# Softmax denominators spread by a DMA in place of a matmul, in a windowed-attention kernel

## The chip, the core and the metric

One core of a Trainium2 chip runs the whole program. Its engines work in parallel, each through its own list of instructions in order, and wait for each other by semaphores: TensorE (PE, matrix products into PSUM), VectorE (DVE), ScalarE (ACT), GpSimd (POOL) and SyncE (SP, which issues DMAs). DMAs can be issued from SyncE's, ScalarE's and GpSimd's queues. The metric is the time of one execution in microseconds on the device.

## What is computed

Two layers on an image tensor x of 2 x 96 x 256 x 256, each added to its input after a group norm. The first is attention in overlapping windows with a convolutional MLP behind it; the second is a clustering layer, which the change leaves alone. The reference of the first, cut to what matters:

```python
# 16 x 16 windows at step 14: 19 x 19 = 361 positions in each of 2 images
y = _layernorm(tok, norm1_w, norm1_b)                 # tok: (windows, 256, 96)
q = (y @ wq); k = (y @ wk); v = (y @ wv)              # 4 heads; 16 wide, 16 wide, 24 wide
attn = jax.nn.softmax(einsum('bhnd,bhmd->bhnm', q, k) / sqrt(16), axis=-1)
tok = einsum('bhnm,bhmd->bhnd', attn, v) @ wproj + tok
# windows are added back into the image, overlaps halved, then the MLP:
y = _gelu(_layernorm(tok2, norm2_w, norm2_b) @ fc1_w + fc1_b)        # 192 channels
dw = _gelu(conv 5x5, one filter per channel (y) + dw_b)
tok2 = (y + dw) @ fc2_w + fc2_b + tok2
```

## The kernel before

The program runs in stages, one after the other, with a barrier between: statistics, norm, attention (`stage_attend`), expand (`stage_expand`: the first MLP matrix), depthwise convolution (`stage_conv`), contract, a small affine stage, cluster. Within a stage every engine runs the function `step(t, m, has)` once per step through `pipeline`, which peels the first and last steps and unrolls the rest in a loop (by four in attention). The order of work on an engine is the order in which `step` is written; there is no planner.

**Attention.** A step handles one window position in both images, a "pair" t. A pair passes through the steps: in step t its scores are made, two steps earlier its queries, keys and values, one step later its transposed scores and their exponentials, two steps later the second half of its value product, the denominators and the projection.

- Scores: eight units (`s_unit`, two matmuls each, line 487) go to two PSUM buffers `psS`; unit u waits until VectorE has reduced unit u-2 (`reduce`, line 665, which finds row maxima).
- The maxima are negated, transposed on TensorE (line 524, the first matmul of a step), copied to `nmt` (line 674) and carried into two extra rows of `qs` by a DMA that ScalarE issues (line 595). Transposed scores (`t_unit`, line 497, four units, two buffers `psT`) wait for it.
- ScalarE takes the exponentials into `pr` (line 588, four a step). A value product (`pv`, line 509) sums them with the values into `psO`; each head has 32 rows of `psO`, of which the 25th (row `DV`) is its denominator.
- ScalarE copies `psO` to `os_` (line 605). TensorE multiplies `os_` by the constant `denom`, so that each head's denominator stands in all its 32 rows (line 549, fp32, two passes). ScalarE forms 1/d as Exp(-Ln(d)) into `rcp` (lines 614, 616), VectorE multiplies (line 693), TensorE projects (line 573), ScalarE copies to `pw` (line 623) and GpSimd adds it into the image strip (`gather`, lines 765 to 768).
- Queries and keys (line 535) are split into three bf16 parts: ScalarE casts the first (line 601), VectorE forms `rest` (line 683), ScalarE casts the second from it (line 608), GpSimd subtracts for the third (line 747). SyncE then stacks the parts with twelve DMAs of 64 KB (lines 468, 471).

**Expand, convolution.** Expand stores its result `hidden` to memory with a layout of `(MLP, PH, RS, NS, B * PW)`, that is with the nine strips NS next to the innermost 132 floats; a store then writes pieces of 528 bytes. The convolution loads one channel at a time (`hin`, line 1115; 128 partitions, 4752 contiguous bytes each) and four tables (line 1117), convolves by banded matmuls, takes gelu on ScalarE and adds on VectorE; SyncE stores the sum `z` (line 1123).

Of the kernel before, what the change touches and what calls it, by code (L numbers as in the profile page):

```python
# [18 lines left out]
F32 = mybir.dt.float32  # L19
# [7 lines left out]
P = 128  # L27
# [30 lines left out]
def constants():  # L58
# [11 lines left out]
    denom = np.zeros((P, P), np.float32)  # L70
    for h in range(HEADS):
        denom[h * VW + DV, h * VW:(h + 1) * VW] = 1.0
    onecols = np.zeros((1, P), np.float32)
    onecols[0, DV::VW] = 1.0
# [5 lines left out]
    return dict(c_pairs=pairs, c_fold=fold, c_batch=batch, c_same=same, c_headc=headc, c_first=first, c_ident=ident, c_groups=groups, c_centre=centre, c_mean=mean, c_denom=denom, c_onecols=onecols)  # L80
# [123 lines left out]
def stage_affine(nc, e, gain, shift, tag):  # L204

    NT = HW // T
    with ExitStack() as ctx:
# [31 lines left out]
        @block.tensor  # L239
        def _(pe):  # L240
            pe.wait_ge(done, 2)
            nc.tensor.matmul(pm[:, 0, 0:B], e.groups[:], mv[:, :, 0], start=True, stop=True).then_inc(summed, 1)
            pe.wait_ge(done, 6)
            nc.tensor.matmul(pm[:, 1, 0:B], e.groups[:], spread[:], start=True, stop=True).then_inc(summed, 1)
# [132 lines left out]
def stage_attend(nc, e):  # L377
# [19 lines left out]
    with ExitStack() as ctx:  # L397
# [4 lines left out]
        def sem(name):  # L402
# [37 lines left out]
        t_mm, t_exp, pv_mm, o_sb, d_mm, d_ln, d_rcp, o_n, p_mm, p_sb, acc, fin = (  # L440
            sem(n) for n in ("t_mm", "t_exp", "pv_mm", "o_sb", "d_mm", "d_ln", "d_rcp", "o_n", "p_mm", "p_sb", "acc", "fin"))
# [7 lines left out]
        def _(sp):  # L449
            wsrc = ((w_in[:, 0:QK], a["L0_conv_wq"]), (w_in[:, QK:2 * QK], a["L0_conv_wk"]),  # L450
                    (w_in[:, 2 * QK:], a["L0_conv_wv"]), (denom[:], a["c_denom"]),
# [26 lines left out]
        def _(pe):  # L478
            pe.wait_ge(w_done, 1)
            nc.tensor.matmul(psM[C:C + 1, 0:2 * QK + C], n1b[:], w_in[:], start=True, stop=True).then_inc(w_bias, 1)  # L480
# [34 lines left out]
            def step(t, m, has):  # L515
                n, l, o = (m + 2) % U, (m - 1) % U, (m - 2) % U
                if has(t - 1):

                    if has(t + 1):
                        after(pe, v_sb, 1, t + 1, 1)  # L520
                    if has(t - 3):
                        after(pe, p_sb, 1, t - 3, 1)
# [1320 lines left out]
```

## Time and profile before

| | us |
|---|---|
| median of 3 runs (9728.7 to 9741.0) | 9735.5 |
| the profiled execution | 9715.7 |
| its span, first to last instruction | 9714.1 |
| TensorE busy, whole span | 8491.1 (87%) |
| VectorE busy | 6046.7 (62%) |
| ScalarE busy | 5531.9 (57%) |
| GpSimd busy | 1820.9 (19%) |

Most of the time is attention, from about 719 to 4460 us of the span; expand follows to about 5660, the convolution to about 6530, contract to about 7440, and the cluster stage takes the rest. A busy time counts an instruction from start to end, and matmuls overlap each other, so a busy TensorE is not one at its peak. The name behind an arrow in square brackets is the engine that ended the idle time just before an instruction, as far as semaphores show it.

### The profile page before, as it was taken

How to read it: one execution, taken by the hardware profiler on the slowest of the kernel's cores; microseconds unless marked ns; L12 is line 12 of the kernel's file. 1: busy time of each engine (PE TensorE's matmuls, PEld its weight loads, DVE VectorE, ACT ScalarE, POOL GpSimd, SP SyncE). 2: the span in 40 equal slices, each digit the busy share in tenths (PEclk: the TensorE clock that was granted, in tenths of full speed). 3: DMA queues.
4: the chain of work that ended last, by engine and by line, in shares of the span. 5: the costliest groups of instructions: out<-in, count | busy, mean ns of one | idle time of the engine just before them, and what ended most of it. 6: DMA issues, size and time to landing. Idle time of an engine off the chain costs nothing. (4 is left out here: it accounts for less than half of the span.)

```text
span 9714.1 us, 166508 instructions
## 1 busy us (share of the span) xinstructions
PE 8491.1 (87%) x47619; PEld 4250.7 (44%) x47619; DVE 6046.7 (62%) x11587; ACT 5531.9 (57%) x8674; POOL 1820.9 (19%) x2460
## 2 busy tenths in 40 slices
PE   2979999999999999996888879986766999989998
PEld 1325555555555555552322335542222555545554
DVE  6347777777777777774344446653334777757776
ACT  2976777777777777775888842221112444434444
POOL 0002333333333333332000012223332000000000
PEclk9989999999999999998999999997777999989999
DMA  7653333333333333323888889999997011111110
GB/s 270 201 173 94 115 108 101 103 113 110 102 101 113 114 101 102 109 96 99 197 197 192 197 228 306 307 290 274 285 273 208 26 52 52 39 39 52 52 52 26
DMA packets 1072225, 1376.88 MB, mean 142 GB/s; under 512 B 120994, under 2 KB 892258, under 8 KB 1053346
## 3 DMA queue, kind: packets, MB, share of 16 engines
q1 hardware_dynamic: 1029216, 1263.12, 45.2%
q0 software_dynamic: 30672, 110.12, 4.2%
q10 hardware_dynamic: 12274, 2.96, 0.1%
q8 instruction: 21, 0.34, 0.0%
q14 instruction: 42, 0.34, 0.0%
HBM read 655.98 MB, written 432.93 MB: 112 GB/s over the span
## 5 line engine op out<-in xcount | busy, mean ns | idle before, releaser
L665 DVE TENSOR_REDUCE at_mx<-at_psS 128x2 f32<-128x512 f32 x2888 | 1895.7, 688 | 378.7 <-PE at_psS L487 309.1
L588 ACT ACTIVATE at_pr<-at_psT 128x1024 f32<-128x1024 f32 x1444 | 1439.1, 1022 | 516.6 <-PE at_psT L497 516.6
L487 PE MATMUL at_psS<-at_ks,at_qs 96*128 96x256 bf16 x5776 | 997.9, 274 | 5.4 <-DMA at_ks<-at_parts 3.0
L497 PE MATMUL at_psT<-at_qs,at_ks 98*128 98x256 bf16 x5776 | 873.9, 273 | 97.4 <-DMA at_qs<-at_nmt 97.4
L1263 PE MATMUL ct_ps<-ct_zin,ct_w 96*96 96x512 f32 x1024 | 627.1, 781 | 291.2 <-DVE ct_out L1302 252.4
L1146 PE MATMUL cv_ps<-cv_hin,cv_band 128*128 128x390 f32 x2304 | 779.6, 496 | 87.5 <-POOL cv_band L1134 79.6
L487 PEld LDWEIGHTS at_psS<-at_ks,at_qs 96*128 96x128 bf16 x5776 | 506.5, 98 | 626.9 <-DVE at_mx L665 359.3
L509 PE MATMUL at_psO<-at_pr,at_vs 128*32 128x256 f32 x11552 | 773.0, 385 | 2.1 <-ACT at_pr L588 2.1
L1177 DVE TENSOR_TENSOR cv_z<-cv_d,cv_hin 64x1152 f32<-64x1152 f32 x384 | 539.4, 1405 | 315.5 <-ACT cv_d L1162 309.5
L497 PEld LDWEIGHTS at_psT<-at_qs,at_ks 98*128 98x128 bf16 x5776 | 522.4, 97 | 339.4 <-issue 281.5
L1146 PEld LDWEIGHTS cv_ps<-cv_hin,cv_band 128*128 128x128 f32 x2304 | 427.8, 190 | 439.6 <-POOL cv_band L1134 71.2
L747 POOL TENSOR_TENSOR at_parts<-at_rest,at_parts 128x512 f32 (+1 forms) x361 | 416.5, 1154 | 1082.7 <-ACT at_parts L608 1082.5
L1573 ACT ACTIVATE cl_fsq<-cl_ps_p 128x512 f32<-128x512 f32 x512 | 305.8, 597 | 543.2 <-PE cl_ps_p L1450 543.1
L1450 PE MATMUL cl_ps_p<-cl_g,cl_wft 97*128 97x512 f32 x1024 | 553.7, 624 | 44.8 <-ACT cl_g L1567 44.7
L1162 ACT ACTIVATE cv_d<-cv_ps,cv_bias 128x1170 f32<-128x1170 f32 x192 | 237.4, 1237 | 605.8 <-PE cv_ps L1146 493.6
L1276 ACT ACTIVATE ct_res<-ct_xin,ct_shift,ct_gain 96x1024 f32<-96x1024 f32 x128 | 151.7, 1232 | 755.4 <-DMA ct_ain<-attended 755.4
L1450 PE MATMUL cl_ps_p<-cl_g,cl_wvt 97*128 97x512 f32 x1024 | 577.2, 647 | 0.3
L972 PE MATMUL ex_ph<-ex_yt,ex_w1n 96*96 96x512 f32 x1024 | 516.7, 630 | 59.4 <-ACT ex_hid L1007 59.3
L1134 POOL COPY cv_band<-cv_bandr 128x256 f32<-128x256 f32 x192 | 219.3, 1142 | 1800.5 <-DMA cv_bandr<-taps_padded 1796.0
L1302 DVE TENSOR_TENSOR ct_out<-ct_ps,ct_res 96x512 f32<-96x512 f32 x256 | 159.5, 680 | 583.8 <-DMA x<-ct_out 534.2
L1263 PEld LDWEIGHTS ct_ps<-ct_zin,ct_w 96*96 96x96 f32 x1024 | 214.5, 217 | 703.6 <-issue 430.9
L509 PEld LDWEIGHTS at_psO<-at_pr,at_vs 128*32 128x32 f32 x11552 | 301.3, 109 | 485.1 <-ACT at_pr L588 282.7
(205 smaller groups left out, 14842.4 us busy)
## 6 DMA issues: line engine op xcount, KB each, us to landing
at_qs<-at_parts SPq DMA_DIRECT2D x2166, 64.0 KB, 2.5
at_ks<-at_parts SPq DMA_DIRECT2D x2166, 64.0 KB, 2.5
hidden<-ex_hid SPq DMA_DIRECT2D x144, 792.0 KB, 9.6
cv_hin<-hidden SPq DMA_DIRECT2D x192, 594.0 KB, 4.8
hidden_sum<-cv_z SPq DMA_DIRECT2D x192, 576.0 KB, 4.4
ct_zin<-hidden_sum SPq DMA_DIRECT2D x126, 768.0 KB, 15.7
at_ys<-y_normed POOLq DMA_DIRECT2D x152, 384.0 KB, 5.0
stats_xin<-x SPq DMA_DIRECT2D x24, 2048.0 KB, 7.1
```

Source lines behind the costliest of these rows:

```text
L487: mm = nc.tensor.matmul(psS[:, u % 2, (h % 2) * TOK:(h % 2 + 1) * TOK], qs[0:KQ, m, h, b * TOK + nt * P:b * TOK + nt * P + P], ks[0:KQ, m, ...
L497: mm = nc.tensor.matmul(psT[:, u % 2, h % 2, kt * TOK:(kt + 1) * TOK], ks[0:KM, m, h, b * TOK + kt * P:b * TOK + kt * P + P], qs[0:KM, m, ...
L509: mm = nc.tensor.matmul(psO[h * VW:(h + 1) * VW, b * TOK:(b + 1) * TOK], vs[:, m, b * 2 + kt, h * VW:(h + 1) * VW], pr[:, 2 * b + h // 2, ...
L588: nc.scalar.activation(pr[:, u].rearrange("p h k n -> p h (k n)"), psT[:, u % 2, :, :], ACT.Exp).then_inc(t_exp, 1)
L665: nc.vector.tensor_reduce(mx[:, 2 * hp:2 * hp + 2, b * 2 + nt], psS[:, u % 2, :].rearrange("p (h k) -> p h k", h=2), AX.X, ALU.max).then_i ...
L747: nc.gpsimd.tensor_tensor(part[:, 2, :], rest[:], part[:, 1, :], ALU.subtract).then_inc(qk_lo, 1)
L972: nc.tensor.matmul(ph[:, k % 2, :], w1n[:, k % 2 * C:(k % 2 + 1) * C], yt[:, o, s * T:(s + 1) * T], start=True, stop=True).then_inc(h_mm, 1)
L1146: mm = nc.tensor.matmul(ps[:, m % 2, j, 0:JN * NO].rearrange("p (k b o) -> p (k b) o", k=JN, b=B), band[:, m, sh].rearrange("p s r -> p (s ...
L1177: nc.vector.tensor_tensor(z[rows, m].rearrange("p k b w -> p (k b) w"), d[rows, m % 2].rearrange("p j (q o) -> p (j q) o", o=WB + 1)[:, :, ...
L1263: mm = nc.tensor.matmul(ps[:, s, :], w2[:, k, :], zin[:, m, k, :, s, :], start=(k == 0), stop=(k == G - 1))
L1450: nc.tensor.matmul(ps_p[:, u % 2, :], w[:, f * P:(f + 1) * P], g[:, m, h * T:(h + 1) * T], start=True, stop=True).then_inc(S["p_mm"], 1)
L1573: nc.scalar.activation(fsq[:, m, f, h * T:(h + 1) * T], ps_p[:, u % 2, :], ACT.Square).then_inc(S["f_sq"], 1)
```

## The change

In attention the constant `denom` and its matmul (line 549) are removed. After copying `psO` to `os_`, ScalarE issues a DMA from its own queue that reads the four denominator rows of `os_` and writes each to 32 partitions of a new tile `rb`. Ln, Exp and the multiplication of a pair move to the next step, so projection and everything after it come one step later (`pipeline` drains three steps in place of two, GpSimd's `LAG` goes from 5 to 6). Ln and Exp now stand at the head of ScalarE's step, ahead of the first cast; the multiplication stands on VectorE right after `rest`, ahead of the reductions 3 to 5. The second cast of the split moves from ScalarE to GpSimd. `w_in` shares the space of `pw`.

Elsewhere: `hidden` gets the layout `(MLP, NS, PH, RS, B * PW)`, so that a store of expand writes pieces of 2112 bytes and a load of the convolution reads nine pieces of 528 bytes a partition; the convolution's stores of `z` are issued from ScalarE's queue, one step late; the constant `groups` is loaded in the affine stage in place of the start.

```diff
@@ attention, TensorE
-                    after(pe, d_ln, 1, t)
+                    after(pe, o_sb, 1, t)
-                if has(t - 2):
-                    after(pe, o_sb, 1, t - 2, 1)
-                    nc.tensor.matmul(psO[:], denom[:], os_[:], start=True, stop=True).then_inc(d_mm, 1)
-                if has(t - 2):
-                    after(pe, o_n, 1, t - 2, 1)
+                if has(t - 3):
+                    after(pe, o_n, 1, t - 3, 1)
...
-            pipeline(pe, NP, U, 2, 2, step)
+            pipeline(pe, NP, U, 2, 3, step)
@@ attention, ScalarE
+                if has(t - 3):
+                    after(act, spread, 16, t - 3, 16)
+                    nc.scalar.activation(rb[:], rb[:], ACT.Ln).then_inc(d_ln, 1)
+                    after(act, d_ln, 1, t - 3, 1)
+                    nc.scalar.activation(rb[:], rb[:], ACT.Exp, scale=-1.0).then_inc(d_rcp, 1)
...
                     nc.scalar.copy(os_[:], psO[:]).then_inc(o_sb, 1)
-                if has(t + 2):
-                    after(act, qk_rest, 1, t + 2, 1)
-                    nc.scalar.copy(parts[:, n % 2, 1, :], rest[:]).then_inc(qk_mid, 1)
+                    after(act, o_sb, 1, t - 2, 1)
+                    nc.scalar.dma_start(rb[:], os_[DV::VW, :].unsqueeze(1).to_broadcast([HEADS, VW, T2])).then_inc(spread, 16)
                 if has(t - 1):
                     exp(t - 1, 0)
-                if has(t - 2):
-                    after(act, d_mm, 1, t - 2, 1)
-                    after(act, p_mm, 1, t - 2)
-                    nc.scalar.activation(rcp[:], psO[:], ACT.Ln).then_inc(d_ln, 1)
-                    after(act, d_ln, 1, t - 2, 1)
-                    nc.scalar.activation(rcp[:], rcp[:], ACT.Exp, scale=-1.0).then_inc(d_rcp, 1)
@@ attention, VectorE
+                if has(t - 3):
+                    after(dve, d_rcp, 1, t - 3, 1)
+                    after(dve, p_mm, 1, t - 3)
+                    nc.vector.tensor_tensor(rcp[:], os_[:], rb[:], ALU.mult).then_inc(o_n, 1)
                 if has(t):
                     for u in range(3, 6):
                         reduce(t, u)
-                if has(t - 2):
-                    after(dve, d_rcp, 1, t - 2, 1)
-                    nc.vector.tensor_tensor(rcp[:], os_[:], rcp[:], ALU.mult).then_inc(o_n, 1)
@@ attention, GpSimd
-            LAG = 5
+            LAG = 6
+                after(pool, qk_rest, 1, p, 1)
+                after(pool, qk_lo, 1, p)
+                nc.gpsimd.tensor_copy(part[:, 1, :], rest[:]).then_inc(qk_mid, 1)
@@ expand, stores
-                            sp.dma_start(hid6[g, :, :, r:r + RW, k, :],
-                                         hid[:, o, g].rearrange("c s r b w -> c s r (b w)")).then_inc(stored[o], 16)
+                            sp.dma_start(hid6[g, :, k, :, r * B * PW:(r + RW) * B * PW],
+                                         hid[:, o, g].rearrange("c s r b w -> c s (r b w)")).then_inc(stored[o], 16)
@@ layout of hidden in memory
-    e.hid = dram("hidden", (MLP, PH, RS, NS, B * PW))
+    e.hid = dram("hidden", (MLP, NS, PH, RS, B * PW))
@@ convolution
-                    sp.dma_start(hin[:, m].rearrange("p k b w -> p (k b w)"), hid3[bass.ds(c, 1)].squeeze(0)).then_inc(loaded[m], 16)
+                    sp.dma_start(hin[:, m].rearrange("p k b w -> p k (b w)"), hid3[bass.ds(c, 1)].squeeze(0)).then_inc(loaded[m], 16)
-                    after(sp, added, 2, t)
-                    sp.dma_start(z3[bass.ds(t - 1, 1)].squeeze(0), z[:, o].rearrange("p k b w -> p k (b w)")).then_inc(stored[o], 16)
+                    after(act, added, 2, t)
+                    nc.scalar.dma_start(z3[bass.ds(t - 1, 1)].squeeze(0), z[:, o].rearrange("p k b w -> p k (b w)")).then_inc(stored[o], 16)
```

ScalarE in attention's loop, before: from the DMA of the row maxima (`at_qs<-at_nmt`) to Ln and Exp, which follow the first exp (`at_pr`).

```order
L595 DMA at_qs<-at_nmt 2x16x128 [waits at_nmt_sb]
L96 REGISTER_ALU
L600 ISA [waits at_qk_mm]
L601 CAST at_parts<-at_psM 128x512 [waits at_stacked0]
...
L605 COPY at_os<-at_psO 128x512 [waits at_o_n,at_pv_mm]
L608 CAST at_parts<-at_rest 128x512 [waits at_qk_rest]
...
L588 ACTIVATE at_pr<-at_psT 128x1024 [waits at_pv_mm]
L614 ACTIVATE at_rcp<-at_psO 128x512 [waits at_p_mm,at_d_mm]
L616 ACTIVATE at_rcp<-at_rcp 128x512 [waits at_d_ln]
```

Ln and Exp stood behind the first exp and waited for the matmul (`at_d_mm`). The same place in the changed kernel, to the first exp (its line numbers are some five lower):

```order
L593 DMA at_qs<-at_nmt 2x16x128 [waits at_nmt_sb]
L91 ISA
L596 ACTIVATE at_rb<-at_rb 128x512 [waits at_spread]
L598 ACTIVATE at_rb<-at_rb 128x512 [waits at_d_ln]
L91 REGISTER_ALU
L604 CAST at_parts<-at_psM 128x512 [waits at_stacked2,at_qk_mm]
...
L608 COPY at_os<-at_psO 128x512 [waits at_o_n,at_pv_mm]
L610 DMA at_rb<-at_os 128x1x512 [waits at_o_sb]
...
L91 ISA [waits at_t_mm]
L586 ACTIVATE at_pr<-at_psT 128x1024 [waits at_pv_mm]
```

Ln and Exp have moved ahead of the first cast, the second cast is gone, and the spreading DMA stands between the copy of `os_` and the first exp. VectorE in the middle of the same step, before, from reduction 2 to reduction 3 (`at_mx`):

```order
L665 TENSOR_REDUCE at_mx<-at_psS 128x2 [waits at_s_mm]
L96 REGISTER_ALU
L683 TENSOR_TENSOR at_rest<-at_psM,at_parts 128x512 [waits at_qk_lo,at_qk_hi]
L96 REGISTER_ALU
L665 TENSOR_REDUCE at_mx<-at_psS 128x2 [waits at_s_mm]
```

Reduction 3 followed `rest`. The same stretch of VectorE in the changed kernel:

```order
L660 TENSOR_REDUCE at_mx<-at_psS 128x2 [waits at_s_mm]
L91 REGISTER_ALU
L676 TENSOR_TENSOR at_rest<-at_psM,at_parts 128x512 [waits at_qk_lo,at_qk_hi]
L680 TENSOR_TENSOR at_rcp<-at_os,at_rb 128x512 [waits at_p_mm,at_d_rcp]
L91 REGISTER_ALU
L660 TENSOR_REDUCE at_mx<-at_psS 128x2 [waits at_s_mm]
```

The multiplication (`at_rcp`) has come in between `rest` and reduction 3; it stood behind the copy of the values, ahead of reduction 6.

## Rows read from the trace of the kernel before

**Rows 1.** Busy time by stretch, core 0; stretch, us, engines (count), clock, DMA share, GB/s.
```profile
720.00:4440.00 3720.00, 3559.10 (x28386) 1981.61 (x28386) 2742.08 (x5041) 2631.08 (x3588) 1266.82 (x2158) 1.00 0.33 105
...
4550.00:5660.00 1110.00, 947.69 (x2015) 325.13 (x2013) 439.17 (x495) 978.68 (x1385) 0.00 (x0) 0.96 0.80 190
...
5690.00:6530.00 840.00, 773.79 (x2293) 424.44 (x2291) 539.35 (x384) 237.45 (x192) 218.03 (x190) 1.00 1.00 300
```

**Rows 2.** Attention's opening transpose by source line, then a row of the waits.
```profile
L524 PE MATMUL at_psM<-at_identb,at_nmx x329: 229/229/230, 1010.3 to 4396.6; 128*32 128x128 bf16 x165
...
PE at_psT L497 <- DMA at_qs<-at_nmt: 97.4, 130, 1.7
```

**Rows 3.** Timeline of one attention step: start us, us, engine, line, operation, [idle before].
```profile
2527.18 0.23 PE L524 MATMUL at_psM<-at_identb,at_nmx 128*32 128x128 bf16 x1
...
2527.29 1.02 ACT L588 ACTIVATE at_pr<-at_psT 128x1024 f32<-128x1024 f32 x1 [0.96 <-PE at_psT L497]
...
2527.45 0.21 DVE L674 COPY at_nmt<-at_psM 32x128 bf16<-32x128 bf16 x1 [1.28 <-PE at_psM L524]
...
2527.70 0.62 ACTq L595 DMA_DIRECT2D at_qs<-at_nmt  x1
...
2528.94 0.59 ACT L601 CAST at_parts<-at_psM 128x512 bf16<-128x512 f32 x1 [0.63 <-PE at_psM L535]
...
2529.77 0.68 DVE L683 TENSOR_TENSOR at_rest<-at_psM,at_parts 128x512 f32<-128x512 f32 x1
...
2530.49 1.29 DVE L665 TENSOR_REDUCE at_mx<-at_psS 128x2 f32<-128x512 f32 x2
...
2530.95 1.02 PE L549 MATMUL at_psO<-at_os,at_denom 128*128 128x512 f32 x2
...
2531.81 0.38 PE L487 MATMUL at_psS<-at_ks,at_qs 96*128 96x256 bf16 x2
...
2532.77 0.63 ACT L616 ACTIVATE at_rcp<-at_rcp 128x512 f32<-128x512 f32 x1
...
2533.58 0.60 PE L497 MATMUL at_psT<-at_qs,at_ks 98*128 98x256 bf16 x4
...
2533.82 0.68 DVE L693 TENSOR_TENSOR at_rcp<-at_os,at_rcp 128x512 f32<-128x512 f32 x1
...
2534.02 0.39 PE L487 MATMUL at_psS<-at_ks,at_qs 96*128 96x256 bf16 x2
...
2534.42 1.28 DVE L665 TENSOR_REDUCE at_mx<-at_psS 128x2 f32<-128x512 f32 x2
...
2534.56 1.10 PE L573 MATMUL at_psM<-at_rcp,at_wp 128*96 128x512 f32 x2 [0.16 <-DVE at_rcp L693]
...
2537.13 0.23 PE L524 MATMUL at_psM<-at_identb,at_nmx 128*32 128x128 bf16 x1
```

**Rows 4.** Timeline, two rows of later steps: transposed scores of unit 0, row-maxima copy.
```profile
2541.25 0.61 PE L497 MATMUL at_psT<-at_qs,at_ks 98*128 98x256 bf16 x4 [0.64 <-DMA at_qs<-at_nmt]
...
2559.06 0.21 DVE L674 COPY at_nmt<-at_psM 32x128 bf16<-32x128 bf16 x1 [1.42 <-PE at_psM L524]
```

**Rows 5.** Line 693 by source: duration ns min/median/max, first and last start.
```profile
L693 DVE TENSOR_TENSOR at_rcp<-at_os,at_rcp x361: 680/681/909, 747.3 to 4459.1; 128x512 f32<-128x512 f32 x181
```

**Rows 6.** DMA view: queue, packets, MB, share; then issues, count, KB each, us to landing.
```profile
q10 hardware_dynamic: 12274, 2.96, 0.1%
...
at_qs<-at_parts SPq DMA_DIRECT2D x2166, 64.0 KB, 2.5
...
n_xin<-x SPq DMA_DIRECT2D x64, 768.0 KB, 5.2
```

**Rows 7.** Expand: two timeline rows; then who waited for line 1045, us, times.
```profile
5195.00 2.73 DVE L1037 SCALAR_TENSOR_TENSOR ex_tin<-ex_xin,gain,ex_ain 96x512 f32<-96x512 f32 x4 [14.75 <-DMA ex_ain<-attended]
...
5198.90 1.07 PE L978 MATMUL ex_pc<-ex_tin,centre 96*96 96x512 f32 x2 [2.87 <-DVE ex_yt L1045]
...
  PE ex_pc L978: 17.0, 10
```

More of the change, by code:

```diff
@@ L79, in constants @@
     first = np.broadcast_to(np.arange(NC1, 0, -1, dtype=np.float32), (P, 64, NC1)).copy()
-    return dict(c_pairs=pairs, c_fold=fold, c_batch=batch, c_same=same, c_headc=headc, c_first=first, c_ident=ident, c_groups=groups, c_centre=centre, c_mean=mean, c_denom=denom, c_onecols=onecols)
+    return dict(c_pairs=pairs, c_fold=fold, c_batch=batch, c_same=same, c_headc=headc, c_first=first, c_ident=ident, c_groups=groups, c_centre=centre, c_mean=mean)
 class Env:
@@ L214, in stage_affine @@
         std = sb("std", [C, B])
+        groups = ctx.enter_context(nc.sbuf_tensor(f"{tag}_groups", [C, C], F32))
         pm = ctx.enter_context(nc.psum_tensor(f"{tag}_pm", [C, 2, T], F32))
+        known = ctx.enter_context(nc.semaphore(f"{tag}_known"))
         done = ctx.enter_context(nc.semaphore(f"{tag}_done"))
@@ L219, in stage_affine, with _ @@
         block = ctx.enter_context(nc.Block())
+        @block.sync
+        def _(sp):
+            sp.dma_start(groups[:], e.aps["c_groups"]).then_inc(known, 16)
         @block.vector
@@ L240, in _ @@
         def _(pe):
+            pe.wait_ge(known, 16)
             pe.wait_ge(done, 2)
-            nc.tensor.matmul(pm[:, 0, 0:B], e.groups[:], mv[:, :, 0], start=True, stop=True).then_inc(summed, 1)
+            nc.tensor.matmul(pm[:, 0, 0:B], groups[:], mv[:, :, 0], start=True, stop=True).then_inc(summed, 1)
             pe.wait_ge(done, 6)
-            nc.tensor.matmul(pm[:, 1, 0:B], e.groups[:], spread[:], start=True, stop=True).then_inc(summed, 1)
+            nc.tensor.matmul(pm[:, 1, 0:B], groups[:], spread[:], start=True, stop=True).then_inc(summed, 1)
         @block.scalar
@@ L479, in _ @@
             pe.wait_ge(w_done, 1)
-            nc.tensor.matmul(psM[C:C + 1, 0:2 * QK + C], n1b[:], w_in[:], start=True, stop=True).then_inc(w_bias, 1)
+            nc.tensor.matmul(psM[C:C + 1, 0:2 * QK + C], n1b[:], w_in, start=True, stop=True).then_inc(w_bias, 1)
             pe.wait_ge(w_done, 6)
@@ L541, in step @@
                     s_unit(t, m, 3)
-                if has(t):
                     s_unit(t, m, 4)
@@ L625, in step @@
                     exp(t - 1, 3)
-            pipeline(act, NP, U, 2, 2, step)
+            pipeline(act, NP, U, 2, 3, step)
         @block.vector
@@ L675, in step @@
                 if has(t):
-                    reduce(t, 0)
-                if has(t):
-                    reduce(t, 1)
-                    reduce(t, 2)
+                    for u in range(3):
+                        reduce(t, u)
                 if has(t + 2):
@@ L1119, in step @@
                                              [[PH, RS], [TQ * PH, 2], [1, RS * PH]])).then_inc(loaded[m], 16)
-                if has(t - 1):
-                    o = (m - 1) % U
-                    after(sp, added, 2, t)
-                    sp.dma_start(z3[bass.ds(t - 1, 1)].squeeze(0), z[:, o].rearrange("p k b w -> p k (b w)")).then_inc(stored[o], 16)
-            pipeline(sp, MLP, U, U, 1, step)
-            for m in range(U):
-                sp.wait_ge(stored[m], 16 * (MLP // U))
+            pipeline(sp, MLP, U, U, 0, step)
         @block.gpsimd
```

59 lines of the change are left out of this document (29 added, 30 removed).

## The prediction

> **What bounds the kernel now.** I read first the busy time by stretches [rows 1]. Attention holds 3720 of the 9714 us of the span; TensorE is at full clock there and shows 96% busy, VectorE 74%, ScalarE 71%, the DMA engines a third. Expand is at 0.96 of the clock with DMA engines at 0.80. In the depthwise convolution the DMA engines are at 1.00 while TensorE is busy 774 of 840 us. The change touches all three; the large piece is attention.
>
> A busy TensorE need not be the bound, so I read one step of attention in order of time [rows 3]. Times below count from the transpose that opens the step (line 524, at 2527.18); the next one is at 9.95. The step goes round between TensorE and VectorE: scores are made two buffers ahead, VectorE takes the maxima, and each score unit waits for the maximum two units back. In the second half TensorE does transposed scores, projection and values, and VectorE has little to do. The denominator matmul (line 549) starts at 3.77 and score unit 5 follows at 4.63, so it holds TensorE for 0.86 us. Unit 7 starts at 6.84 and its two matmuls need 0.22 (four take 0.44, from 2533.58 to 2534.02); the projection starts at 7.38, so it waits about 0.32 for the normalised values of line 693.
>
> Not all steps are this short. Over 328 steps the transpose comes every (4396.6 - 1010.3) / 328 = 10.32 us [rows 2]. One part of the excess is the wait for the row maxima that a DMA carries to the scores, 97.4 us in 130 of the 361 pairs [rows 2], 0.64 in the step shown [rows 4]. Another is the step at the loop's turn, one in four, where VectorE waits 1.42 in place of 1.28 us [rows 3, 4].
>
> **The change in attention, step by step.** It takes 361 matmuls of 0.86 us (310 us) from TensorE. Whether they come back depends on what unit 5 waits for next. That is the maximum of unit 3 (two buffers), and ahead of it on VectorE now stand `rest` and the multiplication; ahead of `rest`, on ScalarE, now stand Ln and Exp. Ahead of those, ScalarE issues the row-maxima DMA, which ends at 1.14 (0.62 us from 2527.70); the last exp of the old pair ends at 1.13, so neither waits for the other. Then:
> Ln 1.14 to 1.77 and Exp to 2.40 (0.63 us each, line 616, since both now read SBUF);
> the cast of line 601 to 2.99 (it began at 1.76 before);
> `rest` at 3.05 (0.06 to hand over, as from the end of line 693 at 2534.50 to the projection at 2534.56), 0.46 later than before;
> the multiplication at 3.65 and the reduction at 4.25 (0.60 from one VectorE start to the next, lines 693 to 665), ending 0.69 later (1.29 for two less 0.60) at 4.94;
> unit 5 at 5.10 (0.16, the idle that the projection's row shows behind VectorE).
> So unit 5 starts 0.47 later than before although a matmul is gone: TensorE idles for what it no longer computes. From unit 5 to the next transpose it was 5.32; the projection's 0.32 goes, because its input is ready since 4.33, which leaves 5.00. The step is 10.10; with the loop's turn every fourth step (0.14) 10.14. The late row-maxima DMA no longer counts: its latest usual end, 0.64 behind, lies before 5.10.
>
> What the other moved instructions do: the single buffer `os` makes its copy wait for the multiplication (4.33); copy 4.39 to 4.98, ScalarE's issue of the spreading DMA 5.04 to 5.66 (0.62 as line 595), first exp to 6.68 (1.02, line 588). Queued behind that issue on ScalarE is this exp, and on TensorE the transposed scores of unit 2 wait for it: free at 6.84, wanted at 5.10 + 1.77 = 6.87. This is a tie, so I add 0.05: 10.19. The second cast goes from ScalarE to GpSimd, which is busy 1267 of 3720 us; its subtraction, and with it SyncE's twelve stacking DMAs, come under 1 us later for a pair that is used two steps on, so nothing there. Attention gives (10.32 - 10.19) x 361 = 47 us. One more draining step at the end, Ln to projection without cover, costs about 5. The groups constant loaded in its own small stage lies beside VectorE's work: 0.
>
> The multiplication has two SBUF inputs. Line 693, the same operation, took 681 ns in the median and 909 at most [rows 5], so a bound of 0.23 a step lies there; I take 0, near the median. The Trainium skill (SBUF — State Buffer, SBUF: two separate sides) says that such a VectorE operation and a GpSimd operation reading SBUF take a shared port for a whole instruction, the first to start blocking the other. By it the multiplication, at 3.65, comes ahead of the GpSimd cast, which waits for `rest`, and keeps its 0.68; by the row's upper end the step grows by 0.23. No row here shows the two side by side.
>
> The spreading DMA carries 256 KB inside SBUF. Nearest rows, from issue to landing: 2.5 us for 64 KB within SBUF and 5.2 for 768 KB from memory [rows 6]. From its issue to ScalarE's next Ln it has 10.19 + 1.14 - 5.04 = 6.29 us. Both ends fit, so 0.
>
> **Expand and convolution.** Stores of `hidden` go in pieces of 2112 B in place of 528, four times fewer. Loads reach VectorE late there: a 14.75 us wait holds the next normalisation, and TensorE idles 2.87 [rows 7]. That wait is behind 17.0 us of TensorE's idle time, ten times. I take 10 us of gain, between 0 and 22 (the 17, and some slow clock behind it).
> The convolution pays with loads of 528 B in place of 4752, and stores its result from ScalarE's queue. Behind that issue waits the next gelu, but ScalarE is busy 237 of 840 us. Gain at most 840 - 774 = 66, when TensorE alone is left. Loss: expand, where over half of the bytes are 528 B pieces, moves 190 / 0.80 = 237 GB/s at a full DMA share, the convolution 300 [rows 1]; 0.608 MB at 237 in place of 300 is 0.54 us a channel, 103 us for 192. I take 0, since the convolution moves over half of its bytes in 512 B pieces already.
>
> Sum: -47 + 5 - 10 + 0 = -52. The profiled run took 9715.7 us (span 9714.1), the median is 9735.5; I apply the difference to the median: 9683. Its own range is 9605 (66 and 12 us more gain) to 9740 (half of the convolution's loss).
>
> **The rivals.**
> 1. *The new loop closes too late (slower).* Multiplication, copy of `os`, spreading DMA, Ln, Exp, cast, `rest`, multiplication is a ring, one turn a step. Without the DMA it is 0.71 + 0.63 + 0.63 + 0.59 + 0.06 + 0.60 + 0.68 = 3.90, so from 6.29 us of landing on each further us costs 361. Against: both rows lie below. For: the stacking DMAs share the engines, and the spread reads only four partitions. ScalarE's present DMA, into two partitions, makes 12274 / 361 = 34 packets, its 32 row pieces and 2 more, as if two engines carried it [rows 6]; if the spread from four partitions runs on four, each carries 64 KB against 48 KB in the 768 KB load on sixteen, and 5.2 x 64 / 48 is 6.9 us at most. That costs 0.61 x 361 = 220: 9900. The Trainium skill (DMA: Bandwidth & Descriptors, Why a DMA increments its semaphore by 16 and not by 1) gives the rule: a DMA takes the largest number of engines up to 16 that divides the slowest dimension on both sides. The 34 packets agree with it; by it the spread has four engines.
> 2. *The tie falls the wrong way (slower).* The multiplication at its 909 ns, or a longer issue on ScalarE: 0.23 x 361 = 83 more, 9766.
> 3. *The 528 B loads cost what the stores did (slower).* 9683 + 103 = 9786.
> 4. *The matmul's time comes back whole (faster).* -310 + 5 - 10: 9420. For it, TensorE's 96%; against, unit 5's wait for unit 3's maximum stands in the code.
> 5. *Nothing moves*: the terms cancel, 9716 to 9755.
>
> **How the numbers follow.** A measurement tells 0.2% (19 us) from no change. Forecast 0.48 (0.40 of it below 9716, 0.08 within), rival 1 0.08, rival 2 0.20 (0.01 within), rival 3 0.12 (0.01 within), rival 4 0.04, rival 5 0.08. Faster 0.44, within 0.18, slower 0.38. The range 9600 to 9850 leaves out rivals 1 and 4 and the outer ends of the rest.
>
> **What would show it.** Right: no matmul of the denominator; TensorE idle before score unit 5, put down to VectorE's maxima, about 1.3 us a step; transposes 10.1 to 10.3 us apart; the projection without its wait; the row-maxima wait gone from what matters. Rival 1 shows as ScalarE idle before Ln, put down to the DMA into `rb`; rival 2 as TensorE waiting for the first exp; rival 3 as a convolution stretch over 870 us; rival 4 as steps of 9.5 us. A clock below 1.00 in attention's stretch would upset all of it.

## The result and the profile after

The changed kernel takes 10522.7 us in the median of four runs (10505.9 to 10549.9) against 9738.3 for the kernel before, a ratio of 1.0815 with a 95% interval of 1.0789 to 1.0842. The profiled execution has a span of 10518.3 us, 804 more than the span before. The forecast was 9683, with a range to 9850: wrong in sign and size.

By stage, from the first to the last instruction that names a tile of the stage, attention grew from 3837 to 4650 us (+813), expand went from 1141 to 1116 (-26), the convolution from 861 to 854 (-8) and contract from 914 to 937 (+24). All others moved by 1 us or less. So the loss is attention's.

The busy times by stretch of the kernel after, the counterpart of [rows 1] (stretch, us, PE, PEld, DVE, ACT, POOL busy, clock, DMA share, GB/s): attention, expand, convolution.

```profile
720.00:5250.00 4530.00, 3662.67 (x27705) 2034.28 (x27703) 2750.47 (x5046) 2467.83 (x3231) 1563.27 (x2517) 0.90 0.40 107
5363.00:6448.00 1085.00, 923.11 (x2014) 316.25 (x2012) 439.00 (x494) 976.80 (x1384) 0.00 (x0) 0.98 0.69 194
6478.00:7309.00 831.00, 770.81 (x2297) 428.46 (x2295) 548.28 (x384) 237.44 (x192) 189.81 (x190) 1.00 1.07 304
```

TensorE was busy 96% of attention's stretch before; now it is 81%, and its granted clock fell from 1.00 to 0.90. The opening transpose by source, as in [rows 2], gives the step: (5250.0 - 729.3) / 360 = 12.56 us, where it was 10.32.

```profile
L525 PE MATMUL at_psM<-at_identb,at_nmx x361: 229/229/263, 729.3 to 5250.0; 128*32 128x128 bf16 x181
```

The waits in attention after (us in all, times, longest) name three new ones. Two are for a DMA; the one between them, score units that wait for VectorE's maxima, is the idle time that the forecast took into its step:

```profile
ACT at_rb L596 <- DMA at_rb<-at_os: 448.0, 312, 3.5
PE at_psS L489 <- DVE at_mx L660: 375.9, 275, 2.5
PE at_psS L489 <- DMA at_ks<-at_parts: 367.8, 158, 4.0
...
PE at_psT L499 <- DMA at_qs<-at_nmt: 114.6, 153, 5.7
```

The first is ScalarE before Ln (line 596), waiting for the spread: the sign that rival 1 was to be known by. The third stood in no account: score unit 0 waits for stacked keys, which SyncE's DMAs bring (the stacks, from here on). Two steps in order of time, with SyncE's own rows (start us, us, engine, line, operation, idle before):

```profile
2505.91 0.61 ACTq L610 DMA_DIRECT2D at_rb<-at_os  x1
...
2507.20 8.46 SPq L470 DMA_DIRECT2D at_qs<-at_parts  x6
...
2511.41 0.23 PE L525 MATMUL at_psM<-at_identb,at_nmx 128*32 128x128 bf16 x1
...
2512.19 1.10 PE L536 MATMUL at_psM<-at_xw,at_wqk 97*128 97x512 f32 x2
...
2513.71 0.63 ACT L596 ACTIVATE at_rb<-at_rb 128x512 f32<-128x512 f32 x1 [1.16 <-DMA at_rb<-at_os]
...
2515.70 6.42 SPq L473 DMA_DIRECT2D at_ks<-at_parts  x6
...
2517.59 0.61 ACTq L610 DMA_DIRECT2D at_rb<-at_os  x1
...
2522.63 0.23 PE L525 MATMUL at_psM<-at_identb,at_nmx 128*32 128x128 bf16 x1
...
2526.17 0.63 ACT L596 ACTIVATE at_rb<-at_rb 128x512 f32<-128x512 f32 x1 [2.40 <-DMA at_rb<-at_os]
...
2526.83 1.03 PE L489 MATMUL at_psS<-at_ks,at_qs 96*128 96x256 bf16 x4 [3.97 <-DMA at_ks<-at_parts]
...
2527.66 1.92 PE L536 MATMUL at_psM<-at_xw,at_wqk 97*128 97x512 f32 x2
```

Three things are to be seen here. The spread issued at 2505.91 lets Ln start at 2513.71, 7.80 us on, and the next one takes 8.58; over all steps the median is 8.0. From Ln to the next issue is 3.88 (2513.71 to 2517.59), so the ring closes after about 11.9 us. Second, SyncE needs 8.46 and 6.42 us for two times six issues; in the kernel before, the first six take 3.7 us in the median. Single issues of the first batch take up to 2.4 us in place of 0.59, while the spread is under way. Over all steps SyncE's twelve issues take 11.2 us in the median, where they took 7.7. The keys come late, and unit 0 stands 3.97 us. Third, the projection to queries and keys (line 536) takes 1.10 us in the first step and 1.92 in the second, behind that idle time: the granted clock is 1.00 from 2512.10 to 2513.40 and 0.50, the lower level of 1.2 GHz, from 2527.60 to 2529.70.

The DMA view of attention's stretch has the reason for the 8 us (queue, packets, MB, share of 16 engines; then issues, count, KB, us to landing):

```profile
q1 hardware_dynamic: 346560, 284.18, 19.7%
q10 hardware_dynamic: 59926, 97.60, 10.9%
...
at_qs<-at_parts SPq DMA_DIRECT2D x2166, 64.0 KB, 4.0
```

ScalarE's queue makes 59926 / 361 = 166 packets a step. The row maxima make 34 of them [rows 6]; 132 are left, the 128 rows of the spread and 4 more. Where the row maxima's 2 extra packets told of two DMA engines, these 4 tell of four. SyncE's queue (q1) makes 346560 / 4332 = 80 packets for each of its stacking DMAs, 64 pieces of 1 KB and 16 more: by the same reading they use sixteen engines, and so those four too. The spread's queue fills 0.109 x 16 x 4659 us (the view is of 671 to 5330), 22.5 us of an engine's time a step, of which less than 1 is the row maxima's: some 5.4 us on each of four engines. In the trace its packets run from 1.3 to 7.5 us behind the start of the issue (medians). The stacked queries land after 4.0 us, where [rows 6] has 2.5.

### The profile page after: what moved, and what is told of

Same layout as the page of the kernel before. It is cut to its first block and busy times, and to the rows that moved or that the text cites. A ratio compares the mean times of both kernels' runs of the same rounds, so it can differ in the third digit from the quotient of the medians.

```text
span 10518.3 us, 166205 instructions
## 1 busy us (share of the span) xinstructions
PE 8565.1 (81%) x46897; PEld 4295.7 (41%) x46897; DVE 6062.2 (58%) x11587; ACT 5363.9 (51%) x8313; POOL 2090.9 (20%) x2821
## 5 line engine op out<-in xcount | busy, mean ns | idle before, releaser
L489 PE MATMUL at_psS<-at_ks,at_qs 96*128 96x256 bf16 x5776 | 1104.3, 297 | 752.1 <-DVE at_mx L660 375.9
L499 PE MATMUL at_psT<-at_qs,at_ks 98*128 98x256 bf16 x5776 | 979.4, 297 | 118.3 <-DMA at_qs<-at_nmt 114.8
L511 PE MATMUL at_psO<-at_pr,at_vs 128*32 128x256 f32 x11552 | 832.7, 409 | 2.5 <-ACT at_pr L586 2.5
L499 PEld LDWEIGHTS at_psT<-at_qs,at_ks 98*128 98x128 bf16 x5776 | 554.6, 106 | 455.9 <-issue 309.5
L742 POOL CAST at_parts<-at_rest 128x512 f32 (+1 forms) x361 | 292.9, 811 | 1526.7 <-DVE at_rest L676 1508.9
L1125 POOL COPY cv_band<-cv_bandr 128x256 f32<-128x256 f32 x192 | 191.1, 995 | 1794.9 <-DMA cv_bandr<-taps_padded 1749.1
```

Source lines behind the costliest of these rows:

```text
L489: mm = nc.tensor.matmul(psS[:, u % 2, (h % 2) * TOK:(h % 2 + 1) * TOK], qs[0:KQ, m, h, b * TOK + nt * P:b * TOK + nt * P + P], ks[0:KQ, m, ...
L499: mm = nc.tensor.matmul(psT[:, u % 2, h % 2, kt * TOK:(kt + 1) * TOK], ks[0:KM, m, h, b * TOK + kt * P:b * TOK + kt * P + P], qs[0:KM, m, ...
L511: mm = nc.tensor.matmul(psO[h * VW:(h + 1) * VW, b * TOK:(b + 1) * TOK], vs[:, m, b * 2 + kt, h * VW:(h + 1) * VW], pr[:, 2 * b + h // 2, ...
L742: nc.gpsimd.tensor_copy(part[:, 1, :], rest[:]).then_inc(qk_mid, 1)
```

## Experiments

**How many engines carry the spread.** The theory: four engines make the spread slow, which closes the ring late (rival 1) and holds up the stacking DMAs that share those engines. The rivals: the second cast's move to GpSimd makes the stacks late, or a DMA of 256 KB inside SBUF takes 8 us however it is cut. The first kernel puts the ones columns of the value weights at every fourth column, and the values between them, so that 32 partitions hold denominators:

```diff
- nc.vector.memset(wv[C:C + 1, :, DV:DV + 1], 1.0)
+ nc.vector.memset(fours(wv[C:C + 1])[:, :, 0:1], 1.0)
...
- nc.scalar.dma_start(rb[:], os_[DV::VW, :].unsqueeze(1).to_broadcast([HEADS, VW, T2]))
+ nc.scalar.dma_start(rb[:], os_[0::4, :].unsqueeze(1).to_broadcast([P // 4, 4, T2]))
```

> The kernel after with one thing other: the ones columns of the value weights stand at every fourth column, so 32 partitions hold denominators and the spreading DMA reads 32 partitions, four rows out of each, in place of 4 partitions, 32 rows out of each. Bytes (128 packets of 2 KB), issue and place in the order are the same. Theory A (the spread runs on four DMA engines, 32 packets of 166 ns each, closes the ring late and holds the stacking DMAs up): 8 packets an engine, from issue to Ln 8.0 - 24 x 0.166 = 4.0 us, the ring 3.9 + 4.0 = 7.9 us, below the step of 10.2; attention's step 12.56 to about 10.2, total 10523 - 2.36 x 361 = 9671. Theory B (the late stacks come from the second cast's move to GpSimd and not from the spread): SyncE's twelve issues still take about 11 us and the step stays above 11.2, total above 10030. Theory C (landing time of a DMA within SBUF hangs on its bytes): issue to Ln stays 8.0, total 10520.

Measured: 9698.6 us (9689.5 to 9701.3), ratio to before 0.9945 (0.9925 to 0.9965). The transpose by source, the DMA view and the stretch of attention:

```profile
L525 PE MATMUL at_psM<-at_identb,at_nmx x361: 229/229/263, 738.6 to 4435.0; 128*32 128x128 bf16 x181
```

```profile
q10 hardware_dynamic: 64258, 97.62, 7.6%
...
at_qs<-at_parts SPq DMA_DIRECT2D x2166, 64.0 KB, 2.5
...
at_rb<-at_os ACTq DMA_DIRECT2D x361, 256.0 KB, 2.4
```

```profile
720.00:4410.00 3690.00, 3280.07 (x27533) 1833.04 (x27534) 2733.42 (x5015) 2410.88 (x3211) 1562.83 (x2513) 0.99 0.43 131
```

The step is (4435.0 - 738.6) / 360 = 10.27 us. The queue now makes 178 packets a step, 128 + 34 + 16: sixteen engines. The spread lands after 2.4 us (theory A had 4.0), the stacks after 2.5 again, and SyncE's twelve issues take 7.8 us. One edit of where the denominators stand takes away the whole loss of 824 us, with the casts, the order and the bytes as in the kernel after. The two rivals fall.

**Half of the engines.** The same layout, read from 8 partitions:

```diff
- os_[0::4, :].unsqueeze(1).to_broadcast([P // 4, 4, T2])
+ os_[0::16, :].unsqueeze(1).to_broadcast([P // 16, 16, T2])
```

> As the run with 32 source partitions, but reading 8 of them, 16 rows out of each. Theory A: eight engines with 16 packets each, issue to Ln 8.0 - 16 x 0.166 = 5.3 us, the ring 9.2 us and still below the step: 10.2 to 10.5, total 9671 to 9780, with the stacks held up half as long. Theory C: 8.0 us to Ln and 10520.

Measured: 9755.4 us in one run, with a step of (4478.3 - 738.2) / 360 = 10.39.

```profile
L525 PE MATMUL at_psM<-at_identb,at_nmx x361: 229/229/266, 738.2 to 4478.3; 128*32 128x128 bf16 x181
```

```profile
q10 hardware_dynamic: 61370, 97.61, 11.9%
```

170 packets a step, 128 + 34 + 8: eight engines. The trace's last packet of the spread ends 7.5, 4.4 and 2.1 us behind the start of its issue with four, eight and sixteen engines (medians). At 4.4 the ring closes in time and SyncE's twelve issues take 8.7 us, which is under a step; 0.12 us a step is left of the loss. A packet of the spread takes as long with eight engines as with four (158 and 159 ns), so that the gain from four to eight comes of their number. With 32 source partitions it takes 86 ns; how much of that second gain comes of the number of engines, and how much of the place of the values, was not separated.

**The ring's wait alone, and the held-up stacks alone.** Two kernels, run once each, take the loss apart. In the first only the next copy into `os_` waits for the spread, which is still sent; the trace shows no time lost to that wait:

```diff
- after(act, spread, 16, t - 3, 16)
- nc.scalar.activation(rb[:], rb[:], ACT.Ln).then_inc(d_ln, 1)
+ after(act, p_mm, 1, t - 3)
+ nc.scalar.activation(rcp[:], os_[:], ACT.Exp, scale=0.0).then_inc(d_ln, 1)
...
+ after(act, spread, 16, t - 2)
  nc.scalar.copy(os_[:], psO[:]).then_inc(o_sb, 1)
```

> The kernel after, with the spreading DMA still issued at its place and as large, but Ln and Exp read the kept values themselves in place of the spread ones, so nothing in the ring waits for it (only the next copy into its source does). The first activation is an exponential of zero times the input, and normalisation is left out in effect. Theory A1 (only the ring's wait counts): step 10.2, total 9671. Theory A2 (the spread on four engines also holds up the stacking DMAs, whose twelve issues on SyncE take 11.2 us in place of 7.7): SyncE alone sets the step, 11.2 to 11.8, total 10030 to 10250. Theory D (the loss lies in the new order, not in the DMA): step stays 12.5, total 10520.

Measured: 10605.2 us, more than the kernel after. All three numbers were missed; the one that comes nearest, of a loss by the new order, is ruled out by the kernel with 16 engines, which has that order. The rows are the transpose, a wait, and the stretch:

```profile
L525 PE MATMUL at_psM<-at_identb,at_nmx x361: 229/229/267, 738.6 to 5363.6; 128*32 128x128 bf16 x181
```

```profile
PE at_psS L489 <- DMA at_ks<-at_parts: 720.3, 173, 8.8
```

```profile
720.00:5200.00 4480.00, 3532.41 (x26727) 1919.05 (x26731) 2654.66 (x4870) 2361.95 (x3117) 1522.35 (x2451) 0.88 0.40 105
```

The step is 12.85 us without the ring's wait for the spread. TensorE waits 720 us for keys, twice the 368 of the kernel after, about as often (173 times for 158) but longer: 158 of the 360 steps lie between 10.0 and 10.5, most of the others above 13. The expectation of 10030 to 10250 had the mechanism and counted SyncE's issue time only (11.2 a step). The stretch shows TensorE standing 2.7 us of a step and its clock at 0.88; what makes 12.85 of 11.2 was not tested.

The second keeps the ring and the four engines and sends one stacking DMA a pair in place of twelve:

```diff
- for row, part in enumerate((0, 0, 0, 1, 1, 2)):
-     sp.dma_start(qs[row * DQ:(row + 1) * DQ, n], parts[0:QK, n % 2, part, :]).then_inc(stacked[n], 16)
- for row, part in enumerate((0, 1, 2, 0, 1, 0)):
-     sp.dma_start(ks[row * DQ:(row + 1) * DQ, n], parts[QK:2 * QK, n % 2, part, :]).then_inc(stacked[n], 16)
+ sp.dma_start(qs[0:DQ, n], parts[0:QK, n % 2, 0, :]).then_inc(stacked[n], 16)
...
```

> The kernel after with one stacking DMA a pair on SyncE in place of twelve; the other rows of the stacked scores' inputs keep constants, so that part of the computation is left out. The spread, its four engines and the ring of waits stay. The kernel in which nothing waits for the spread showed that the held-up stacks alone make attention's steps 12.8 us long. If the ring's wait is a second, sufficient cause: issue to Ln stays near 8.0 us, the ring is 3.9 + 8.0 = 11.9 us, steps of 11.9, total 10523 - 0.66 x 361 = 10285. If the ring does no harm by itself: steps of 10.1 to 10.3, total 9640 to 9700.

Measured: 10102.9 us.

```profile
L520 PE MATMUL at_psM<-at_identb,at_nmx x361: 229/229/266, 740.4 to 4815.8; 128*32 128x128 bf16 x181
```

```profile
ACT at_rb L591 <- DMA at_rb<-at_os: 271.7, 244, 1.5
```

```profile
720.00:4780.00 4060.00, 3444.06 (x27478) 1915.74 (x27478) 2747.26 (x5007) 2427.68 (x3205) 1561.21 (x2513) 0.95 0.22 55
```

The step is 11.32. Without the stacks beside it the spread takes 7.3 us in the median and 7.5 on average from issue to Ln, and 3.9 + 7.5 is 11.4: the ring sets the step. So each cause is enough: the ring alone costs (11.32 - 10.27) x 361 = 379 us, the held-up stacks alone (12.85 - 10.27) x 361 = 931, each with what the clock adds. They don't add up to the 824 of both; a step that the ring makes longer gives SyncE more time, which would explain it and is argued only.

**Where the clock comes in.** From the stretches above, TensorE's time in a step is busy plus idle (the stretch's busy time over its length in steps). "Ring alone" is the kernel with one stacking DMA, "stacks alone" the one whose ring does not wait:

| kernel | step, us | busy | idle | clock |
|---|---|---|---|---|
| before [rows 1] | 10.32 | 9.87 | 0.45 | 1.00 |
| 16 engines | 10.27 | 9.13 | 1.14 | 0.99 |
| ring alone | 11.32 | 9.60 | 1.72 | 0.95 |
| after | 12.56 | 10.15 | 2.41 | 0.90 |
| stacks alone | 12.85 | 10.13 | 2.72 | 0.88 |

The kernels below "before" have the same matmuls. Of the 2.29 us between 16 engines and after, 1.27 is idle time and 1.02 is the same work done slower. The kernel with 16 engines has 1.14 of idle time a step and keeps its clock.

**Is the wait for reduction 3 what keeps the removed matmul's time?** With 16 engines the step is as long as before, although TensorE has 0.74 us less to do. One step of that kernel in order of time:

```profile
2538.28 0.23 PE L525 MATMUL at_psM<-at_identb,at_nmx 128*32 128x128 bf16 x1
...
2539.55 0.63 ACT L596 ACTIVATE at_rb<-at_rb 128x512 f32<-128x512 f32 x1
...
2540.74 0.57 ACT L604 CAST at_parts<-at_psM 128x512 bf16<-128x512 f32 x1
...
2541.34 0.69 DVE L681 TENSOR_TENSOR at_rest<-at_psM,at_parts 128x512 f32<-128x512 f32 x1 [0.39 <-ACT at_parts L604]
...
2541.95 0.68 DVE L685 TENSOR_TENSOR at_rcp<-at_os,at_rb 128x512 f32<-128x512 f32 x1
2542.35 0.76 POOL L747 CAST at_parts<-at_rest 128x512 f32 x1 [2.56 <-DVE at_rest L681]
2542.55 1.88 DVE L665 TENSOR_REDUCE at_mx<-at_psS 128x2 f32<-128x512 f32 x3
...
2543.30 0.39 PE L489 MATMUL at_psS<-at_ks,at_qs 96*128 96x256 bf16 x2 [1.09 <-DVE at_mx L665]
...
2543.34 0.59 ACTq L610 DMA_DIRECT2D at_rb<-at_os  x1
...
2545.20 0.33 PEld L499 LDWEIGHTS at_psT<-at_qs,at_ks 98*128 98x128 bf16 x4 [0.24 <-ACT at_pr L586]
...
2548.37 0.23 PE L525 MATMUL at_psM<-at_identb,at_nmx 128*32 128x128 bf16 x1
```

Unit 5 (2543.30) stands 1.09 us until reduction 3 is through, behind the multiplication (2541.95) and rest. The recorded expectation below calls 10.09 the median step; it is the length of this one, and the median over all steps is 10.22. The next kernel moves three things, with the spread on 16 engines: Ln and Exp behind the first cast ("hi"), the first exp ahead of the copy of os, and the multiplication behind reduction 3.

```diff
  ScalarE: row-maxima DMA
- Ln, Exp
  cast hi
+ Ln, Exp
+ exp 0
  copy os, spread DMA
- exp 0
  exp 1, exp 2, copy pw, exp 3
  VectorE: rest
- multiplication
  reduction 3
+ multiplication
  reductions 4, 5
```

> The kernel whose spread reads 32 partitions, with Ln and Exp moved behind the hi cast and the first exp moved ahead of the copy of os on ScalarE, and the multiplication moved behind VectorE's reduction 3. In the run with 32 source partitions the step is 10.09 us in the median and TensorE idles 1.1 to 1.2 us of it before score unit 5, until reduction 3, as the prediction's step put it. If that wait is what keeps the removed matmul's time: rest follows the cast at 2.6 as in the kernel before, reduction 3 ends near 3.9, unit 5 starts near 4.0 in place of 5.1, and the step is 9.2 to 9.5 if no other engine is late; total 9699 - 361 x 0.75 = 9430 (9370 to 9500). If ScalarE, with 8.9 us of work and gaps a step, or the multiplication's input is the next bound: 9.7 to 9.9, total 9550. If TensorE's 96% was the bound after all: no change, 9690.

Measured: 9350.4 us (9341.5 to 9361.4), ratio to before 0.9598 (0.9575 to 0.9621), faster than both kernels.

```profile
L525 PE MATMUL at_psM<-at_identb,at_nmx x361: 225/229/264, 738.6 to 4085.6; 128*32 128x128 bf16 x181
```

TensorE's wait for VectorE's maxima, with 16 engines in the old order and then in the new one (us in all, times, longest):

```profile
PE at_psS L489 <- DVE at_mx L665: 297.5, 314, 2.7
```

```profile
PE at_psS L489 <- DVE at_mx L666: 1.3, 3, 0.6
```

The stretch of attention and one step of the reordered kernel:

```profile
720.00:4050.00 3330.00, 3253.02 (x27429) 1841.43 (x27429) 2692.28 (x4996) 2374.53 (x3199) 1568.49 (x2507) 1.00 0.48 145
```

```profile
2534.35 0.23 PE L525 MATMUL at_psM<-at_identb,at_nmx 128*32 128x128 bf16 x1
...
2537.80 0.69 DVE L666 TENSOR_REDUCE at_mx<-at_psS 128x2 f32<-128x512 f32 x1
...
2538.40 0.70 DVE L688 TENSOR_TENSOR at_rcp<-at_os,at_rb 128x512 f32<-128x512 f32 x1
...
2538.55 0.39 PE L489 MATMUL at_psS<-at_ks,at_qs 96*128 96x256 bf16 x2
...
2543.59 0.23 PE L525 MATMUL at_psM<-at_identb,at_nmx 128*32 128x128 bf16 x1
```

Unit 5 starts 4.20 us into the step in place of 5.02, and the mean step is 9.30: TensorE is busy 98% of it. Its wait for the maxima, 0.83 us a step, is gone, and with it the removed matmul's time has come back. The step is shorter by 0.97; the row-maxima wait went too, from 102 us to 10, and as three things moved at once, their shares are not separated.

**The second cast back on ScalarE**, with 16 engines:

```diff
- nc.gpsimd.tensor_copy(part[:, 1, :], rest[:]).then_inc(qk_mid, 1)
...
+ nc.scalar.copy(parts[:, n % 2, 1, :], rest[:]).then_inc(qk_mid, 1)
```

> The kernel whose spread reads 32 partitions, with the second cast back on ScalarE, behind the issue of the spread and ahead of the first exp. The prediction put the move to GpSimd at nothing, and held that TensorE's transposed scores of unit 2 and the first exp tie. By that the cast's 0.59 us delays the first exp and the step grows by up to 0.6 us: total 9699 + 0.55 x 361 = 9900. If ScalarE has room there, no change: 9690 to 9710. If GpSimd's 0.76 us cast costs something, faster: below 9680.

Measured: 9817.5 us in one run.

```profile
L525 PE MATMUL at_psM<-at_identb,at_nmx x361: 229/229/266, 740.6 to 4567.8; 128*32 128x128 bf16 x181
```

The step is 10.63, 0.36 more and not 0.6. The matmuls of the transposed scores now wait 114 us for an exp, in 339 steps, 0.32 us a step; with the cast on GpSimd only their weight loads did. ScalarE has no room for the cast ahead of the first exp, so its move to GpSimd is worth about 130 us in this order.

**Expand, convolution and what follows.** Four kernels with attention as before: both parts of the change, the layout of hidden alone, the convolution's stores from ScalarE's queue alone, and the kernel before once more.

```diff
- e.hid = dram("hidden", (MLP, PH, RS, NS, B * PW))
+ e.hid = dram("hidden", (MLP, NS, PH, RS, B * PW))
...
- sp.dma_start(z3[bass.ds(t - 1, 1)].squeeze(0), ...).then_inc(stored[o], 16)
+ nc.scalar.dma_start(z3[bass.ds(t - 1, 1)].squeeze(0), ...).then_inc(stored[o], 16)
```

> The kernel before with the change's expand and convolution (hidden in another layout, convolution stores from ScalarE's queue) and attention as it was. From the two profiles, expand 1141.3 to 1115.6 us, convolution 861.3 to 853.7, contract 913.6 to 937.3: if contract's 24 us belong to the change, 9738 - 10 = 9728, within the noise; if they are chance of that profile, 9738 - 33 = 9705. As predicted at first: 9728 (10 us of gain in expand, 0 in the convolution).

> The kernel before with hidden in the other layout only: expand stores pieces of 2112 B, the convolution loads pieces of 528 B; the convolution's result is still stored from SyncE's queue. With both parts of that change expand took 1116 to 1119 us in place of 1140 to 1141, the convolution 848 to 856 in place of 861 to 865, and contract, which the change does not touch, 924 to 954 in place of 892 to 914. If the layout brings all of it: expand 1117, convolution 853, contract 935. If the convolution's gain is the queue's, it is 863 here; if contract's loss is the queue's, it is 890 to 915 here and the total 9741 - 25 = 9716.

> The kernel before with the convolution's result stored from ScalarE's queue only. If the queue brings the convolution's 9 us and contract's 30: expand 1140, convolution 853, contract 935, total 9741 + 20 = 9760. If it brings neither: 1140, 863, 890 to 915, total 9741.

> The kernel before, unchanged, for a second profile of it on this chip: contract was 913.6 us in its first profile and 925 to 949 us in the five profiles of kernels with the changed convolution. If that difference is the change's, contract is near 914 again; if it is chance of a profile or a chip, 920 to 950.

The gelu of the convolution by source (first and last start; 191 channels lie between) in before again, layout alone, both:

```profile
L1162 ACT ACTIVATE cv_d<-cv_ps,cv_bias x192: 1236/1237/1239, 5694.5 to 6528.6; 128x1170 f32<-128x1170 f32 x192
```
```profile
L1162 ACT ACTIVATE cv_d<-cv_ps,cv_bias x192: 1236/1237/1239, 5671.9 to 6530.5; 128x1170 f32<-128x1170 f32 x192
```
```profile
L1157 ACT ACTIVATE cv_d<-cv_ps,cv_bias x192: 1236/1237/1240, 5673.8 to 6498.9; 128x1170 f32<-128x1170 f32 x192
```

| kernel | expand | convolution | contract | ratio to before |
|---|---|---|---|---|
| before, first profile | 1141 | 861 | 914 | |
| before, again | 1140 | 865 | 892 | |
| layout alone | 1116 | 889 | 951 | 0.9982 (0.9968 to 0.9997) |
| queue alone | 1153 | 854 | 943 | 0.9983 (0.9971 to 0.9996) |
| both | 1119 | 856 | 927 | 0.9963 (0.9949 to 0.9977) |

Before again took 9700.1 us in its one run, below all seven others of that session (9729.2 to 9770.4), so that single times tell little here. The layout brings expand's 24 us (1116 to 1119 in all nine profiles with it, 1140 to 1153 in the three without) and costs the convolution 26 (4.49 us a channel in place of 4.37); the layout's expectation had 853 or 863 for it, and 889 is neither. With the stores on another queue that cost is gone (4.32), and the queue alone gains 9. Together they gain 36 us of the total, with an interval of 22 to 50. Contract stands open: it was 892 and 914 us in the two profiles of before and 924 to 954 in all ten profiles with either part, though neither part touches it. Both halves show it, so it can't be laid to one of them, and a profile or a chip may differ by 22 us by itself.

## Why the prediction was wrong, point by point

**The step that failed** is the price of the spreading DMA: "Both ends fit, so 0", from landings of 2.5 and 5.2 us against room for 6.29. Measured, it took 8.0 from issue to Ln in the changed kernel, 1.7 more than the room. The rows it was bounded by belong to DMAs on another number of engines, sixteen. The count that would have told was in the text, under rival 1: 34 packets for two partitions. It was made a side case with 0.08, and its upper end of 6.9 was taken from a load whose packets come from memory; with 2 KB pieces inside SBUF on four engines the packets run for 6.2 us, 1.3 us pass before the first of them, and Ln starts 0.5 behind the last. The Trainium skill (DMA: Bandwidth & Descriptors, Why a DMA increments its semaphore by 16 and not by 1) gives the number of engines as the largest up to 16 that divides the slowest dimension of both sides. The runs agree: 4, 8 and 32 source partitions made 4, 8 and 16 packets beyond the rows.

**What was not priced at all** is what the spread does to others. The text asked whether the spread lands in time, and named the shared engines only as a reason why it might not. That SyncE's issues would take up to 2.4 us in place of 0.59, and that the keys would then hold up score unit 0, stood in no term and no rival. The DMA share, a mean over sixteen engines, could not show it: 0.33 before and only 0.40 after. The hold-up of the stacks costs 931 us in the one run without the ring's wait, more than the ring alone.

**The clock** was named as what "would upset all of it", with no price. It was 1.02 us a step, nearly half of the loss.

**Rival 1** is what came, in the place given (ScalarE before Ln, put down to the DMA into rb). Its ring of 3.90 was 3.88. Its price was too low: 9900 at 6.9 us of landing; by its own rule 8.0 gives 9683 + 1.71 x 361 = 10300. No run divides the 220 us from there to 10523 between the stacks and the clock.

**The step without the spread's trouble** was right. The kernel with 16 engines is the changed attention as the forecast took it, and came to 9699 for 9683. That the total is so near is in part luck: against the profile before, attention gave 17 us for 42, expand and convolution together 39 for 10, and contract lost 20 that no term had. The step itself was read rightly. From its transpose (2538.28) Ln starts at 1.27 us (forecast 1.14), the cast at 2.46 (2.40), rest at 3.06 (3.05), the multiplication at 3.67 (3.65), reduction 3 at 4.27 (4.25), unit 5 at 5.02 (5.10), the spread's issue at 5.06 (5.04), the next transpose at 10.09 (10.10). The mean step was 10.27 for 10.19, most of the difference in ten steps of 11.5 us and more. TensorE's idle time before unit 5 was 1.09 for about 1.3.

**Rival 2**, the tie: the transposed scores of unit 2 do wait for the first exp, 0.24 us, at 6.92 for 6.87, without making this step longer than forecast. The multiplication held 681 ns. The shared port of the Trainium skill (SBUF — State Buffer, SBUF: two separate sides) leaves the multiplication its time if it comes first, and so it did: it starts at 2541.95 and takes 0.68, GpSimd's cast at 2542.35 and takes 0.76, where it took 0.60 in a step in which it ran apart from the multiplication. The trace agrees as to who is held up, not as to a full stop: a cast that began only at the multiplication's end (2542.63) would show 0.88. In the reordered kernel the cast comes first (2537.95 in the step shown, where the multiplication follows at 2538.40), and over all steps it is the multiplication that grows, to 816 ns in the median, while the cast takes 612.

**The row-maxima wait** did not go as a row: 102 us in 112 steps are left with 16 engines, 115 in 153 in the kernel after. It lies ahead of the wait for reduction 3 and costs the step little, as argued: with 16 engines the 112 steps that have it take 10.40 us on average, the others 10.21.

**Rival 3**, the 528 B loads: the mechanism is there, at 26 us and not 103, and the other edit of the same change covers it. Expand gained 24 to 26 for 10, just beyond its end of 22; its granted clock went from 0.96 to 0.98. The convolution gained 8 for 0. Contract was not in the sum. The tail of attention behind the last score unit grew by 7.5 us for 5 (1.2 with 16 engines).

**Rival 4**, the matmul's time coming back whole at 9420, was rightly refused for this change; moving Ln, Exp and the multiplication brings it, at 9350.

## What to carry to other kernels

Before moving a broadcast from a matmul to a DMA, count the partitions that it reads: in these runs they set how many DMA engines carry it, and with the values laid so that 32 partitions held them in place of 4, the same bytes landed in less than a third of the time. Price such a DMA twice, by its own landing against the ring that it closes, and by what it does to the issues of another queue whose transfers use the same engines; a mean DMA share shows neither. And when an instruction leaves a busy engine, look for what that engine waits for next: here the time came back only when the work ahead of VectorE's reduction was moved as well. Such a wait can be read before the change from the order of work, as the prediction did.

## What the runs showed of the hardware

The issue of a DMA is not a constant: SyncE's took 0.59 us in the median, and in the kernel after 975 of 4332 took over 1 us, often 2.4 and at most 2.7. Of those 975, 924 overlap a transfer of the spread on ScalarE's queue. What holds the issue no row shows, and it stays open.

Packets of 2 KB inside SBUF took 159 and 158 ns in the median with four and eight engines and 86 with sixteen, read from 32 partitions in place of 4 and 8. So the packets of an engine, 32, 16 and 8 of them, came to 5.1, 2.5 and 0.7 us: from eight engines to sixteen more was gained than their number gives.

Without the ring's wait for the spread the kernel was slower than with it (10605 in one run, 10506 to 10550 in four). TensorE's busy time in a step is the same (10.13 and 10.15 us, at clocks of 0.88 and 0.90), so its clock does not make the difference; it stands longer, 2.72 us for 2.41, in stops of up to 8.8. Why a loop that runs ahead loses more than one that is held evenly was not tested.
